# Expert weights in another layout, their last row loaded after the image steps, and 22 filler matmuls instead of 42

**Profiler page.** The page is one execution under the profiler, slowest core; times in us unless marked ns, Lnnn a source line. Parts: engine busy times, 40 slices in busy tenths (PEclk is TensorE's granted clock), DMA queues, the critical chain, the costliest instruction groups (busy, mean ns, idle before and its releaser), DMA issues.

```text
span 279.8 us, 8114 instructions; the slowest of 8 cores (276.8 to 279.8 us)
## 1 busy us (share of the span) xinstructions
PE 215.9 (77%) x1979; PEld 149.8 (54%) x1979; DVE 214.2 (77%) x890; ACT 204.3 (73%) x544; POOL 173.1 (62%) x372
## 2 busy tenths in 40 slices
PE   0002846667998888999978999999999997778771
PEld 0001312235998788945876676666766663344440
DVE  2679879983337764742688999999999999989765
ACT  2197976893275667583698999989999988865663
POOL 8952111419999935310122678877798788778783
PEclk9999975999999999999999999999999999999998
DMA  6985531362466566159100011001111111000112
GB/s 141 278 254 123 109 102 25 110 216 76 136 217 213 188 174 227 56 152 374 77 2 4 1 40 42 37 2 41 39 41 40 41 40 40 37 6 37 39 41 75
DMA packets 14410, 27.22 MB, mean 97 GB/s; under 512 B 4773, under 2 KB 7515, under 8 KB 14364
## 3 DMA queue, kind: packets, MB, share of 16 engines
q1 hardware_dynamic: 14364, 26.70, 30.9%
HBM read 21.77 MB, written 4.93 MB: 95 GB/s over the span
## 4 chain that ended last, share of the span: by engine, by line
PE 42%; DVE 18%; issue 12%; SPq 11%; DMA 11%; ACT 3%; DVEq 1%; POOL 0%; ACTq 0%; POOLq 0%
PE PS L1317 8%; DMA hs<-xb 8%; SPq L475 7%; DVE work L1228 6%; PE PS L1391 6%; PE PS L1393 5%; PE PS L1392 5%; PE PS L1400 4%; PE PS L1345 3%; DMA toep<-tap_table 3%; PE PS L1327 2%; PE PS L1354 2%; DVE stats L1024 2%; DVE stats L1157 1%; DVE XN L1174 1%
## 5 line engine op out<-in xcount | busy, mean ns | idle before, releaser
L897 ACT ACTIVATE work<-PS,wsel 128x128 f32<-128x128 f32 x256 | 79.3, 382 | 14.3 <-PE PS L1393 13.5
L1228 DVE SCALAR_TENSOR_TENSOR work<-PS,wsel,work 128x128 f32<-128x128 f32 x192 | 65.1, 341 | 9.6 <-PE PS L1393 3.4
L1391 PE MATMUL PS<-weh,XN 128*128 128x384 f16 (+1 forms) x128 | 44.9, 351 | 10.7 <-DVE work L1228 5.4
L1317 PE MATMUL PS<-toep,XN 128*128 128x112 f16 x768 | 48.0, 224 | 6.2 <-DMA toep<-tap_table 4.4
L1317 PEld LDWEIGHTS PS<-toep,XN 128*128 128x128 f16 x768 | 46.9, 98 | 7.5 <-issue 7.5
L1393 PE MATMUL PS<-weh,XN 128*128 128x384 f16 (+1 forms) x128 | 45.0, 352 | 0.0
L1392 PE MATMUL PS<-wel,XN 128*128 128x384 f16 (+1 forms) x128 | 45.0, 351 | 0.0
L684 POOL TENSOR_TENSOR work<-work 128x512 f32<-128x512 f32 x31 | 39.5, 1274 | 3.4 <-ACT work L897 3.3
L915 ACT ACTIVATE work<-XN,nmr,rstd 128x127 f32<-128x127 f32 x64 | 28.7, 526 | 0.0
L1391 PEld LDWEIGHTS PS<-weh,XN 128*128 128x128 f16 x128 | 12.4, 97 | 28.8 <-issue 23.9
L1285 PE MATMUL PS<-XN,perm 128*128 128x512 f16 x36 | 17.2, 477 | 12.6 <-DVE XN L1068 6.0
(11 more groups left out here) (156 smaller groups left out, 563.5 us busy)
## 6 DMA issues: line engine op xcount, KB each, us to landing
toep<-tap_table SPq DMA_DIRECT2D x64, 169.8 KB
hs<-xb SPq DMA_DIRECT2D x9, 512.0 KB, 7.7
XN<-xt SPq DMA_DIRECT2D x8, 512.0 KB, 9.3
y<-work SPq DMA_DIRECT2D x15, 256.0 KB, 2.0
raw<-expert_w SPq DMA_DIRECT2D x1, 512.0 KB
tap_table<-toep SPq DMA_DIRECT2D x2, 238.0 KB, 4.3
wlast<-expert_w SPq DMA_DIRECT2D x1, 448.0 KB
hs<-xb SPq DMA_DIRECT2D x1, 320.0 KB, 3.4
```

Source lines behind the costliest of these rows:

```text
L897: ins = a.activation(ys[:, r, e * C:(e + 1) * C], PY[2 * (r % 2) + 1][:, e * C:(e + 1) * C], ACT.Copy, scale=wsel[:, n % TD, r, DV + e:DV ...
L1228: v.scalar_tensor_tensor(out=acc[:, n % OD, r], in0=PY[2 * (r % 2)][:, e * C:(e + 1) * C], scalar=wsel[:, n % TD, r, e:e + 1], in1=acc[:, ...
L1317: ins = p.matmul(into[:, :, :, lo:hi], XN[:, c, xl, s * WB:s * WB + NBLK], taps[:, :, :, u:u + hi - lo, wl], start=t == 0, stop=t == len(t ...
L1391: p.matmul(bank, hi, wh[s], start=True, stop=False)
```

**Starting point.**

- time, median of 3 runs: 281.58 us (281.16 to 282.0)
- the profiled execution: time: 281.67 us
- its span on the slowest core (3): 279.8 us
- spans of the 8 cores: 276.8 to 279.8 us
- granted TensorE clock, mean by core: 0.969 to 0.980
- PE, DVE, ACT, POOL busy: 215.9, 214.2, 204.3, 173.1 us
- chain that ended last, by engine: PE 42%, DVE 18%, issue 12%, SPq 11%, DMA 11%
- DMA packets: 14410, of them under 512 B 4773, under 2 KB 7515

**Task.**

```python
# x: (4, 128, 128, 128), channels last; C = 128, E = 8 experts, K = 2, 7x7 depthwise kernels
x = x + conv_ref(layernorm(x), ...)      # two depthwise convolutions, a scan of 8 steps, @ W_out + b_out
t = tokens(x)
n = layernorm(t)
router_probs = softmax(n @ router_w + router_b)          # (.., 8)
top_p, top_i = top_k(router_probs, 2); top_p /= sum(top_p)
expert_out = einsum('bnd,edc->bnec', n, expert_w) + expert_b
t = t + sum_k top_p[k] * expert_out[top_i[k]]
```

**Change tried.** The host hands over the expert weights as row, expert, column instead of expert, row, column, so that each of 128 rows is one contiguous piece of 4 KB where it was eight of 512 bytes; the same holds for the last row, which is read by 127 partitions. The loads of the last row, of the router's rows and bias and of the expert bias are issued after the last two image steps instead of before them. The router bias is loaded once per partition and broadcast by the access pattern of VectorE instead of being loaded four times. The convolution is followed by 22 filler matmuls instead of 42.

```diff
-        rb4 = sb("rb4", [128, R, E], f32)
+        rb = sb("rb", [128, E], f32)
...
-        FILLERS, GAP_FILLERS, COLD_GROUPS = 42, 4, 3
+        FILLERS, GAP_FILLERS, COLD_GROUPS = 22, 4, 3
...
-            sp.dma_start(we_raw, expert_w.rearrange("e d c -> d e c")).then_inc(maxima_in, 16)
+            sp.dma_start(we_raw, expert_w).then_inc(maxima_in, 16)
...
+            for k in range(XB + 2, LN_STEPS):
+                ln_load(k)
             sp.wait_ge(abs_ready, 1)
             sp.wait_ge(rows_zero, 1)
             sp.dma_start(we_raw[C - 1:C].rearrange("p e c -> p (e c)"),
                          bass.AP(tensor=expert_b.tensor, offset=0, ap=[[E * C, 1], [1, E * C]])).then_inc(rows_in, 16)
             for p0, p1 in ((0, 112), (112, C - 1)):
-                sp.dma_start(wlast[p0:p1], bass.AP(tensor=expert_w.tensor, offset=(C - 1) * C,
-                                                   ap=[[0, p1 - p0], [C * C, E], [1, C]])).then_inc(rows_in, 16)
+                sp.dma_start(wlast[p0:p1].rearrange("p e c -> p (e c)"),
+                             bass.AP(tensor=expert_w.tensor, offset=(C - 1) * E * C,
+                                     ap=[[0, p1 - p0], [1, E * C]])).then_inc(rows_in, 16)
             sp.dma_start(rwlast[:, :], bass.AP(tensor=router_w.tensor, offset=(C - 1) * E, ap=[[0, 128], [1, E]]))\
               .then_inc(rows_in, 16)
-            rb_src = bass.AP(tensor=router_b.tensor, offset=0, ap=[[0, 128], [0, R], [1, E]])
-            sp.dma_start(rb4[:, :, :], rb_src).then_inc(weights_in, 16)
-            for k in range(XB + 2, LN_STEPS):
-                ln_load(k)
+            rb_src = bass.AP(tensor=router_b.tensor, offset=0, ap=[[0, 128], [1, E]])
+            sp.dma_start(rb[:, :], rb_src).then_inc(weights_in, 16)
             sp.wait_ge(table_ready, 2 * NS)
...
-                v.scalar_tensor_tensor(out=lg[:, :, :].rearrange("p r e -> p (r e)"), in0=PR,
+                v.scalar_tensor_tensor(out=lg[:, :, :], in0=PR.rearrange("p (r e) -> p r e", r=R),
                                        scalar=sc[:, SR:SR + 1],
-                                       in1=rb4[:, :, :].rearrange("p r e -> p (r e)"),
+                                       in1=rb[:, :].unsqueeze(1).broadcast_to([128, R, E]),
                                        op0=ALU.mult, op1=ALU.add).then_inc(lg_ready, 1)
...
-            given("expert_w", [E, C, C]), given("expert_b", [E, C])]
+            given("expert_w", [C, E, C]), given("expert_b", [E, C])]
```

More of the change, by code:

```diff
@@ L1439 @@
               "gate_B_kernel": L0_conv_gate_B_kernel, "W_out": L0_conv_W_out, "b_out": L0_conv_b_out,
-              "router_w": L0_ffn_router_w, "router_b": L0_ffn_router_b, "expert_w": L0_ffn_expert_w,
+              "router_w": L0_ffn_router_w, "router_b": L0_ffn_router_b, "expert_w": np.asarray(L0_ffn_expert_w).transpose(1, 0, 2),
               "expert_b": L0_ffn_expert_b}
```

**Forecast.** The prediction placed both savings on the chain that ends last, with ScalarE's work on h capping the filler gain and VectorE nearly full in the image steps: 281.6 - 2.7 (fillers) - 1.4 (loads) = 277.5 us, range 275.4 to 280.3.

**Effect.** Change in run time: -1.4%.

The kernel after took 277.77 us (median of 4 runs, 276.58 to 278.13) against 281.64 us (281.16 to 282.0) before: a ratio of 0.9857, 95% interval 0.9822 to 0.9893, or 3.9 us less.

A forecast was written before the change was run, and what follows sets the result against it.

The forecast's parts named there:

- The expert loads are worth 1.4 us: Image steps before the convolution: removing VectorE's load waits, at most 2.3 us, counted as 1.4 because ScalarE and TensorE share the bound.
- The pieces and the order take both waits away: Image steps: 4 KB pieces and new load order remove VectorE's waits of 1.44 us (ninth step) and 0.87 us (fifth).
- Twenty fillers free 4.4 us of TensorE, but only 2.2 to 3 us count: Between convolution and first group: TensorE free 4.4 us sooner, gain capped at about 2.2 to 3 us, taken as 2.7.
- The bound named ahead: After the fillers: ScalarE works on h's four pieces until 126.89 us, only then copies turned h, before at 129.11.
- The rival, a fall of the clock: Before the first projection: TensorE idles some 1.4 us, clock halves for first groups, about 284 us; chance of slower 0.05.
- A shift passes through the groups: Behind the fillers: all groups are limited by their own steps, so time saved earlier reaches the end.
- the router bias read by broadcast: Router bias read by broadcast instead of loaded four times: costs nothing visible.

**Why the prediction came out near, and where its terms missed.**

Main cause. The kernel got 3.9 us faster (281.64 to 277.77 us, ratio 0.9857, interval 0.9822 to 0.9893) by two savings of nearly the same size. The convolution starts 2.40 us sooner on the mean of the eight cores (66.26 to 63.86 us), because the expert weights no longer hold up the image steps; with the loads alone changed the ratio was 0.9915 (0.9883 to 0.9947). And the stretch between convolution and first group is 2.09 us shorter (12.81 to 10.72 us), because 20 fillers were cut; with that cut alone the ratio was 0.9884 (0.9792 to 0.9977). The spans, averaged over the eight cores and over every execution used for the times, give the two parts again, 2.3 us for the loads and 2.2 for the fillers on top of them:

| kernel | executions | span of the mean core |
|---|---|---|
| before | 19 | 278.1 us |
| new order alone | 9 | 276.4 us |
| new layout alone | 4 | 275.4 us |
| all new loads, 42 fillers | 10 | 275.8 us |
| filler cut alone | 2 | 274.7 us |
| all new loads, 12 fillers | 10 | 274.9 us |
| all new loads, 22 fillers, 8 more in the gap | 4 | 274.3 us |
| the whole change | 4 | 273.6 us |

Executions of one kernel scatter by 0.4 to 1.3 us (standard deviation); eleven more of the kernel before, taken beside those with 12 fillers and with the gap filled, gave 278.1 us again. The forecast was 277.5 us; the total was near, but one term was too small and the other too large.

**"The expert loads are worth 1.4 us": mis-sized, 2.4 us.** The forecast counted VectorE's two waits for image steps on one core, 0.87 and 1.44 us, 2.3 in all, and discounted them to 1.4, since ScalarE and TensorE were thought to share the bound of that stage. The discount was the failed step. On the core that was read (3, the slowest before) the convolution began 2.56 us sooner (66.78 to 64.22); an earlier wait, for the second image step, shrank there as well, from 2.12 to 1.14 us, which the forecast did not count. VectorE sets the pace there: on every core of both traces the convolution begins 21.5 to 22.3 us after VectorE starts the statistics of the last step. So what it no longer waits arrives whole. On the mean of the eight cores its waits for the fifth and the ninth step came to 2.53 us before and to 0.18 after, which is 2.35 us less, and the convolution started 2.40 us sooner. These are single executions: in the traces of all five kernels with the 4 KB pieces the convolution begins at 63.8 to 64.5 us on the mean core, so that this term is known to about half a microsecond. The 2.3 us by which the spans of many executions differ says that it is well above 1.4.

**"The pieces and the order take both waits away": half right.** With the new layout alone and the old order the convolution started at 63.83 us, all of the gain. With the new order alone and 512-byte pieces it started at 64.85, 1.41 us sooner: the ninth step's wait went, the fifth's stayed. So the size of the pieces is enough, and the new order adds nothing to it in time that these runs show. The layout acts at two places. The small load issued behind the expert weights held SyncE's queue for 2.13 to 3.25 us before, by core, and for 0.68 to 1.13 after the change (0.62 to 1.45 in all the kernels with 4 KB pieces); on one core the fifth image step was issued at 7.11 us with the layout alone instead of at 9.77. And the ninth step's load no longer takes 15.20 us behind the last row: the longest image load took 14.0 to 16.6 us before, by core, 8.9 to 12.7 with the layout alone, 7.9 to 9.5 with the order alone and 9.1 to 10.1 with both. So the order shortens the longest load too, but with the layout alone VectorE already waits for the ninth step on no core. The Trainium skill says in DMA: Bandwidth & Descriptors, section "Why small descriptors are slow (HBM only)", that each operation of a transfer carries 32 bytes of metadata over the fabric. By that alone, 512-byte pieces would cost an estimated 6% (32 of 512). The direction agrees; the size does not, as 12.5 us for 15.2 on the same core is far more, and the measurement decides. What in the queue takes the rest stays open: before, the DMA engines of that core were only 45% busy from 25 to 33 us, so it was not that all of them were full.

**"Twenty fillers free 4.4 us of TensorE, but only 2.2 to 3 us count": the mechanism was right, the 2.7 us too high.** The bound named ahead, that ScalarE can copy the turned h only when its work on the four pieces of h is done, holds. Its copy of the first turned tile came 9.87 us after the first filler and now comes 7.54 after it. With 12 fillers it came at 7.53 to 7.61 on seven of eight cores, though TensorE then had another 2.2 us free. At full clock the gain is 2.36 us, the lower part of the band. The forecast's own rows gave 2.2 (the copy at 129.11 us, ScalarE free at 126.89), and it gave no reason for going above that; the second turn did not go ahead while ScalarE was busy, but waited 1.81 us for the copy. The other 0.27 us of the measured 2.09 went to the two cores of the next step.

**The rival, a fall of the clock: it took place, but was small.** The forecast feared an idle time of some 1.4 us ahead of the first projection, half clock for the first groups and 284 us. The idle time was 1.81 us. On two of eight cores, among them the slowest, the granted clock fell to 0.50 (1.2 for 2.4 GHz) behind the gap in which TensorE waited for ScalarE. It lasted some 3 us, the first projection took 1.87 and 1.91 us instead of 1.05, and these cores gained 1.53 and 1.15 us in this stretch, where the other six gained 2.27 to 2.37. The clock was back for the second projection, so it never came near the 6.5 us of the fear. How often it falls follows what TensorE does there (of the 12 with 22 fillers, eight had the whole change and four the filler cut alone):

| fillers | cores with a slowed first projection |
|---|---|
| 42 (four kernels) | 0 of 32 |
| 22 | 4 of 12 |
| 22, and 8 more in the gap behind the first turn | 0 of 8 |
| 12 | 5 of 8 |

Filling the gap kept the clock full on every core, and with 12 fillers and another wait of 2.1 us ahead of the first turn it fell there already on four cores and stayed at half for nearly 7 us. The mean granted clocks of the executions that were only timed, one figure for a core's whole span, agree: under 0.966 were 33 of 72 with 12 fillers, 6 of 24 with the whole change, 1 of 24 with the gap filled and 5 of 72 with the new loads and 42 fillers. (The kernel before had 19 of 152, so that other dips, in the image steps and the convolution, count in this figure too.) Both speak for the idle time as the cause. The step from 22 fillers to 12 shows it well; that filling the gap is what kept the clock up rests on 0 of 8 against 4 of 12 and 1 of 24 against 6 of 24, strongly suggested, not proven. The Trainium skill, TensorE: Matmul & The Clock Gate, section "Part 1: The HAM clock gate (the "warmup" mystery)", says that the chip's watch over the engine's activity runs free of the kernel, so that the same kernel shows another number of slow matmuls from run to run. The trace agrees, from core to core of one execution: after the same fillers and nearly the same gap (1.80 to 1.81 us) two of the eight cores fell and six did not.

**"A shift passes through the groups": right.** From the first reading of a projection to the end the mean core took 147.62 us before and 147.75 after, and 147.6 to 147.9 in all the runs. That holds for the router bias read by broadcast too, which the forecast put at nothing: with all the new loads and 42 fillers the same stretch took 147.62.

**Why near.** The terms 1.4 and 2.7 make 4.1; measured are 2.40 and 2.09, less 0.46 that the rest took more. The errors of +1.0 and -0.6 and that rest offset each other, and that is luck: the sum is nearer than its terms. On the slowest cores (3 before, 7 after) the parts are 2.32, 0.11, 1.15 and 0.02 us, the 3.6 by which their spans differ.

What stays open: the convolution takes 50 to 55 us from core to core. In the execution with the gap filled TensorE waited 2.5 us for tap loads on one core and 7.3 on another, and the spread of nearly 5 us decided there which core was slowest. In that of the kernel after it was 2.5 us, and the fall of the clock (1.2 us on core 7) decided with it: core 6 ended only 1.1 us before core 7. Filling the gap, 278.74 us and ratio 0.9879 (0.9795 to 0.9963), can't be told from the kernel after by its time. With 12 fillers it can, by the span of the mean core: 274.9 us in ten executions against 273.6 in four with 22, so that cutting further took back more than half of what the cut had gained; 0.5 us of it shows in the stretch behind the first filler (11.20 us for 10.72), and why the rest is longer as well is open.

**What to carry to other kernels.**

Where an engine sets the pace of a stage, as the fixed time from its last step to the next stage shows, count its waits in full, not discounted for its neighbours; and read them on all cores, not on the slowest alone. Filler matmuls are worth only what the next engine in the chain can take up: find the moment it comes free, cut to that, and look whether the idle time that is left stands where the clock is then needed. When a load is late, look first at the size of the pieces of what stands ahead of it in the queue, then at the order.

**What the runs showed of the hardware.**

A load in 1024 pieces of 512 bytes slowed not only the transfers behind it but the issue itself: in the eight cores' traces before, the next DMA instruction on SyncE's queue took 2.13 to 3.25 us (1.97 to 3.25 in all kernels with these pieces), and 0.62 to 1.45 us where the same bytes went in 4 KB pieces. The granted clock fell on 4 of 12 cores after a gap of 1.8 us between turns, was at half for some 3 us, and came back during a string of matmuls and fillers; on 4 of 8 cores that had waited 2.1 to 2.5 us a little earlier it was at half for nearly 7 us.
